# Attention on one core: key scores taken from three single banks in halves, query-score maxima taken over a pair of banks at once

### What is the reference?

```python
S, HD = 1024, 16
scores = einsum('bqhd,bkhd->bhqk', q, k) / sqrt(HD)      # 1024 x 1024 a head
attn = softmax(scores, axis=-1)
ctx = einsum('bhqk,bkhd->bqhd', attn, v)
```

### What was edited?

The key scores no longer use two pairs of banks but the three single banks 2, 3 and 4, each half of 512 columns with a semaphore count of its own, and ScalarE takes the exponential of each half in an operation of its own (two of 128x512 where there was one of 128x1024). The query scores use the pairs of banks 0-1 and 5-6, and VectorE takes the maximum of all 1024 columns in one operation, straight into MX; the 48 small reductions that joined the halves' maxima (L688), and their semaphore, are gone. TensorE issues the same products in another order: the half of a key score that precedes the value products is now one step's first half, and its second half comes first in the next pattern. The value products wait for each half's exponential rather than for the whole. The projection of the values at the start of a phase rotates through three banks rather than four. The diff, without the list of semaphore names:

```diff
...
@@ -171,7 +171,6 @@
         VC = at([P, NH, 8, HD], F32, 0)
         VS = at([P, 4, 8, VW], F32)
         KQ = [[at([KM, S], BF16) for _ in range(4)] for _ in range(2)]
-        MH = at([P, 4, 8, 2], F32)
         MX = at([P, 4, 8], F32)
         MR = at([P, 4, 8], F32)
         MS = at([P, 4, 32], BF16)
@@ -423,10 +422,10 @@
                         project(i, False).then_inc(sem("qk_projected"), 1)
 
         def project_v(pe, l, b):
-            if b >= 4:
-                pe.wait_ge(sem("v_evac"), b - 3)
+            if b >= 3:
+                pe.wait_ge(sem("v_evac"), b - 2)
             for k in range(DC):
-                last = pe.matmul(PS[:, 2 + b % 4, 0:D], XN[:, k, b * P:(b + 1) * P], wv[l][:, k, :], start=k == 0, stop=k == 1)
+                last = pe.matmul(PS[:, 2 + b % 3, 0:D], XN[:, k, b * P:(b + 1) * P], wv[l][:, k, :], start=k == 0, stop=k == 1)
             last.then_inc(sem("v_projected"), 1)
 
         def part(j, n):
@@ -498,11 +497,12 @@
 
         NV = 8 * NH
         ALEAD, BLEAD = 16, 2
-        SQ_BANK = (0, 1, 6, 0, 1, 6, 0, 1, 6, 0, 1, 6, 0, 1, 6, 1)
-
-        def sq_slot(x, half):
-            n = (2 * x + half) % 16
-            return SQ_BANK[n], next(back for back in range(1, 16) if SQ_BANK[(n - back) % 16] == SQ_BANK[n])
+        SQ_BANK = (0, 5)
+        SK_BANK = [2 + n % 3 for n in range(63)] + [3]
+
+        def sk_slot(x, half):
+            n = (2 * x + half) % 64
+            return SK_BANK[n], next(back for back in range(1, 64) if SK_BANK[(n - back) % 64] == SK_BANK[n])
 
         def steps(eng, body):
 
@@ -528,23 +528,23 @@
                 s, qb = x // 8 % 4, x % 8
                 if x % 8 == 0 and half == 0:
                     pe.wait_ge(sem(f"kq_{s}"), 96 * i + 96 * (x // 32 + 1))
+                if half == 0 and not (isinstance(i, int) and 32 * i + x < 2):
+                    pe.wait_ge(sem("max_part"), 32 * i + x - 1)
+                last = pe.matmul(PS[:, SQ_BANK[x % 2] + half, :], KQ[1][s][0:KA, qb * P:(qb + 1) * P],
+                                 KQ[0][s][0:KA, half * 512:(half + 1) * 512], start=True, stop=True)
+                if half == 1:
+                    last.then_inc(sem("sq_done"), 1)
+
+            def scores_k(i, x, half):
+                s, kb = x // 8 % 4, x % 8
+                if kb == 0 and half == 0:
+                    pe.wait_ge(sem(f"mrow_{s}"), 64 * i + 64 * (x // 32 + 1))
                 n = 2 * x + half
-                bank, back = sq_slot(x, half)
+                bank, back = sk_slot(x, half)
                 if not (isinstance(i, int) and 64 * i + n < back):
-                    pe.wait_ge(sem("max_part"), 64 * i + n - back + 1)
-                pe.matmul(PS[:, bank, :], KQ[1][s][0:KA, qb * P:(qb + 1) * P],
-                          KQ[0][s][0:KA, half * 512:(half + 1) * 512], start=True, stop=True).then_inc(sem("sq_done"), 1)
-
-            def scores_k(i, x):
-                s, kb = x // 8 % 4, x % 8
-                if kb == 0:
-                    pe.wait_ge(sem(f"mrow_{s}"), 64 * i + 64 * (x // 32 + 1))
-                if not (isinstance(i, int) and 32 * i + x < 2):
-                    pe.wait_ge(sem("k_taken"), 32 * i + x - 1)
-                for half in range(2):
-                    last = pe.matmul(PS[:, 2 + 2 * (x % 2) + half, :], KQ[0][s][:, kb * P:(kb + 1) * P],
-                                     KQ[1][s][:, half * 512:(half + 1) * 512], start=True, stop=True)
-                last.then_inc(sem("sk_done"), 1)
+                    pe.wait_ge(sem("k_taken"), 64 * i + n - back + 1)
+                pe.matmul(PS[:, bank, :], KQ[0][s][:, kb * P:(kb + 1) * P], KQ[1][s][:, half * 512:(half + 1) * 512],
+                          start=True, stop=True).then_inc(sem("sk_done"), 1)
 
             def values(i, x):
                 s, kb = x // 8, x % 8
@@ -552,8 +552,9 @@
                     pe.wait_ge(sem("vs_ready"), 4 * i + s + 1)
                     if not (isinstance(i, int) and 4 * i + s < 1):
                         pe.wait_ge(sem("o_evac"), 4 * i + s)
-                pe.wait_ge(sem("k_taken"), 32 * i + x + 1)
                 for j in range(4):
+                    if j % 2 == 0:
+                        pe.wait_ge(sem("k_taken"), 64 * i + 2 * x + 1 + j // 2)
                     last = pe.matmul(PS[VW * j:VW * (j + 1), 7, 0:S // 4], VS[:, s, kb, :], PR[:, x % 8, j * (S // 4):(j + 1) * (S // 4)],
                                      start=kb == 0, stop=kb == 7)
                 last.then_inc(sem("pv_done"), 1)
@@ -570,30 +571,32 @@
                 if a == ALEAD - BLEAD:
                     pe.wait_ge(sem("v_evac"), NB)
                 if a >= ALEAD - BLEAD:
-                    scores_k(0, a - (ALEAD - BLEAD))
+                    for half in range(2 if a < ALEAD - 1 else 1):
+                        scores_k(0, a - (ALEAD - BLEAD), half)
 
             def body(i, v0):
                 for x in range(0, 32, 2):
                     more_k = v0 is None or v0 + x + BLEAD < NV
                     more_q = v0 is None or v0 + x + ALEAD < NV
+                    scores_k(i, x + 1, 1)
                     if more_q:
                         scores_q(i, x + ALEAD, 0)
-                    if more_k:
-                        scores_k(i, x + BLEAD)
-                    if more_q:
                         scores_q(i, x + ALEAD, 1)
                     if more_k:
-                        scores_k(i, x + BLEAD + 1)
+                        scores_k(i, x + BLEAD, 0)
+                        scores_k(i, x + BLEAD, 1)
                     if more_q:
                         scores_q(i, x + ALEAD + 1, 0)
                         scores_q(i, x + ALEAD + 1, 1)
+                    if more_k:
+                        scores_k(i, x + BLEAD + 1, 0)
                     values(i, x)
                     values(i, x + 1)
 
             steps(pe, body)
 
-            pe.wait_ge(sem("max_part"), 2 * NV)
-            pe.wait_ge(sem("k_taken"), NV)
+            pe.wait_ge(sem("max_part"), NV)
+            pe.wait_ge(sem("k_taken"), 2 * NV)
             pe.wait_ge(sem("norm_done"), NH // 2)
             for j in range(4):
                 turn_cx(pe, j)
@@ -616,18 +619,18 @@
 
             def body(i, v0):
                 for x in range(32):
-                    act.wait_ge(sem("sk_done"), 32 * i + x + 1)
                     if not (isinstance(i, int) and 32 * i + x < 8):
                         act.wait_ge(sem("pv_done"), 32 * i + x - 7)
-                    act.activation(PR[:, x % 8, :].rearrange("p (a b) -> p a b", a=2),
-                                   PS[:, 2 + 2 * (x % 2):4 + 2 * (x % 2), :], ACT.Exp, scale=HD ** -0.5).then_inc(sem("k_taken"), 1)
+                    for half in range(2):
+                        act.wait_ge(sem("sk_done"), 64 * i + 2 * x + half + 1)
+                        act.activation(PR[:, x % 8, half * 512:(half + 1) * 512], PS[:, sk_slot(x, half)[0], :], ACT.Exp, scale=HD ** -0.5).then_inc(sem("k_taken"), 1)
                     if x % 8 == 1:
                         evac(i, x // 8 - 1)
 
 
             for b in range(NB):
                 act.wait_ge(sem("v_projected"), b + 1)
-                act.activation(VC[:, b // 8 * HEADS:(b // 8 + 1) * HEADS, b % 8, :], heads(PS[:, 2 + b % 4, 0:D]), ACT.Copy)\
+                act.activation(VC[:, b // 8 * HEADS:(b // 8 + 1) * HEADS, b % 8, :], heads(PS[:, 2 + b % 3, 0:D]), ACT.Copy)\
                    .then_inc(sem("v_evac"), 1)
             steps(act, body)
             evac(NV // 32 - 1, 3)
@@ -638,7 +641,7 @@
             def split_max(i, h):
                 s = h % 4
                 c = Chain(pool, sem("max_split"), 12 * i + 3 * h)
-                pool.wait_ge(sem("max_whole"), 4 * i + h + 1)
+                pool.wait_ge(sem("max_part"), 32 * i + 8 * (h + 1))
                 if not (isinstance(i, int) and 4 * i + h < 4):
                     pool.wait_ge(sem("max_turned"), 4 * i + h - 3)
                 m = [MS[:, s, 8 * n:8 * n + 8] for n in range(3)]
@@ -678,14 +681,11 @@
         def attn_dve(v, l):
             def reduce_max(i, x):
                 s, qb = x // 8 % 4, x % 8
-                for half in range(2):
-                    v.wait_ge(sem("sq_done"), 64 * i + 2 * x + half + 1)
-                    v.tensor_reduce(MH[:, s, qb, half:half + 1], PS[:, sq_slot(x, half)[0], :], AX, ALU.max).then_inc(sem("max_part"), 1)
-                if qb == 7:
-                    v.wait_ge(sem("max_part"), 64 * i + 2 * x + 2)
-                    if not (isinstance(i, int) and 32 * i + x < 32):
-                        v.wait_ge(sem("max_parts"), 4 * i + x // 8 - 3)
-                    v.tensor_reduce(MX[:, s, :], MH[:, s, :, :], AX, ALU.max).then_inc(sem("max_whole"), 1)
+                if qb == 0 and not (isinstance(i, int) and 32 * i + x < 32):
+                    v.wait_ge(sem("max_parts"), 4 * i + x // 8 - 3)
+                v.wait_ge(sem("sq_done"), 32 * i + x + 1)
```

(6 more changed lines are left out.)

### Where does the old version spend its time?

One profiled execution on the slowest core, in us unless ns is written; L12 is line 12 of the kernel. 1 busy time (PEld: TensorE's weight loads), 2 busy tenths in 40 slices (PEclk: granted clock), 3 DMA queues, 4 the chain that ended last, 5 costly groups with the idle time before them and its releaser, 6 DMA issues. The chain is left out here.

```text
span 1382.3 us, 23105 instructions
## 1 busy us (share of the span) xinstructions
PE 1160.3 (84%) x7632; PEld 674.2 (49%) x7632; DVE 758.6 (55%) x1683; ACT 648.0 (47%) x951; POOL 268.5 (19%) x460
## 2 busy tenths in 40 slices
PE   3789999999983999667458999999999986599993
PEld 2353333333382888631225333333336665488882
DVE  2689999999543000137468999999961135100003
ACT  3546666666730333136045666666674221233330
POOL 4331110011002344210022301111001000344431
PEclk9999999999975999978579999999999995699997
DMA  7122222222012566400113222222201011466665
GB/s 103 13 35 36 37 35 35 30 29 35 2 46 97 154 188 194 131 10 18 51 46 47 36 33 30 33 35 35 35 2 35 0 46 46 123 196 192 193 187 169
DMA packets 63253, 96.63 MB, mean 70 GB/s; under 512 B 21132, under 2 KB 41236, under 8 KB 62932
## 3 DMA queue, kind: packets, MB, share of 16 engines
q1 hardware_dynamic: 55972, 81.32, 25.9%
q0 software_dynamic: 7040, 13.90, 3.7%
q10 hardware_dynamic: 176, 0.59, 0.2%
HBM read 63.36 MB, written 13.24 MB: 55 GB/s over the span
## 5 line engine op out<-in xcount | busy, mean ns | idle before, releaser
L683 DVE TENSOR_REDUCE arena<-PS 128x1 f32<-128x512 f32 x768 | 488.3, 684 | 41.6 <-PE PS L535 41.3
L622 ACT ACTIVATE arena<-PS 128x1024 f32<-128x1024 f32 x384 | 372.0, 1021 | 144.2 <-PE PS L545 143.7
L535 PE MATMUL PS<-arena 96*128 96x512 bf16 x768 | 269.8, 384 | 29.1 <-DVE arena L683 20.9
L545 PE MATMUL PS<-arena 99*128 99x512 bf16 x768 | 228.2, 380 | 4.5 <-DMA arena<-arena 1.8
L557 PE MATMUL PS<-arena 128*32 128x256 f32 x3072 | 205.6, 385 | 0.3 <-ACT arena L622 0.3
L1070 DVE TENSOR_TENSOR arena<-PS,arena 128x384 f32<-128x384 f32 x34 | 19.0, 558 | 305.8 <-PE PS L1011 305.8
L535 PEld LDWEIGHTS PS<-arena 96*128 96x128 bf16 x768 | 74.0, 97 | 191.3 <-DVE arena L683 101.1
L1011 PE MATMUL PS<-arena 128*128 128x192 f32 x816 | 141.6, 331 | 1.6 <-DVE arena L1070 1.6
L1011 PEld LDWEIGHTS PS<-arena 128*128 128x128 f32 x816 | 131.7, 190 | 12.8 <-issue 12.8
L557 PEld LDWEIGHTS PS<-arena 128*32 128x32 f32 x3072 | 80.1, 109 | 106.1 <-issue 55.3
L1049 ACT ACTIVATE arena<-PS,arena 128x256 f32<-128x256 f32 x204 | 78.0, 481 | 86.4 <-PE PS L1001 86.4
(11 more groups left out here) (169 smaller groups left out, 1086.2 us busy)
## 6 DMA issues: line engine op xcount, KB each, us to landing
arena<-in_moe_w SPq DMA_DIRECT2D x68, 576.0 KB, 4.2
arena<-arena SPq DMA_DIRECT2D x96, 96.0 KB, 2.7
arena<-arena SPq DMA_DIRECT2D x96, 64.0 KB, 2.7
arena<-yrows SPq DMA_DIRECT2D x12, 384.0 KB, 5.4
arena<-in_moe_b SPq DMA_DIRECT2D x34, 96.0 KB
arena<-arena SPq DMA_DIRECT2D x96, 32.0 KB, 2.3
arena<-arena SPq DMA_DIRECT2D x192, 1.5 KB
xrows<-arena SPq DMA_DIRECT2D x2, 1536.0 KB, 6.6
```

The source lines that it names most:

```text
L535: pe.matmul(PS[:, bank, :], KQ[1][s][0:KA, qb * P:(qb + 1) * P], KQ[0][s][0:KA, half * 512:(half + 1) * 512], start=True, stop=True).then_ ...
L545: last = pe.matmul(PS[:, 2 + 2 * (x % 2) + half, :], KQ[0][s][:, kb * P:(kb + 1) * P], KQ[1][s][:, half * 512:(half + 1) * 512], start=Tru ...
L622: act.activation(PR[:, x % 8, :].rearrange("p (a b) -> p a b", a=2), PS[:, 2 + 2 * (x % 2):4 + 2 * (x % 2), :], ACT.Exp, scale=HD ** -0.5) ...
L683: v.tensor_reduce(MH[:, s, qb, half:half + 1], PS[:, sq_slot(x, half)[0], :], AX, ALU.max).then_inc(sem("max_part"), 1)
```

### How fast was the old version?

| What | Value |
|---|---|
| time, median of 3 | 1381.85 us |
| the profiled execution: its own time, its span | 1384.11 us, 1382.3 us |
| PE, DVE, ACT, POOL busy, share of the span | 84%, 55%, 47%, 19% |
| L683, VectorE maxima | 768 of them, 488.3 us |
| L622, ScalarE exponentials | 384 of them, 372.0 us |
| L535, L545, TensorE scores | 768 each, 269.8 us and 228.2 us |
| L557, TensorE values | 3072, 205.6 us |

### What was predicted before the run?

The prediction took VectorE to set the pace mid-attention, with TensorE close behind. From 1382 us it took 23 for full patterns, added 6 at the ends and took 3 at the starts: about 1362 us, range 1346 to 1381.

### What happened to the run time?

Faster: a run takes 1.5% less time than it did.

The changed kernel takes 1363.1 us (median of 4 runs, 1361.01 to 1364.35), against 1382.24 us for the kernel before in the same comparison: a ratio of 0.9848, 95% interval 0.9828 to 0.9869. It is 1.5% faster. The profiled execution has a span of 1362.5 us, 19.8 us less than before.

The account below looks back on a forecast made before the run.

Parts of the forecast that it names:

- The wide maximum: Query scores on VectorE: one maximum of 1024 columns for two of 512, with less joining, saves 0.25 us a pattern.
- only two buffers: Query scores: VectorE's bursts at a head's end against two buffers keep some of the gain; pattern expected at 2.86 us.
- VectorE sets the pace, at 2.99 us a pattern: Middle of each attention: VectorE, busy 36.5 of 40 us, limits the two-step pattern to 2.99 us, TensorE close behind.
- The predicted 0.13 us a pattern: Middle of each attention: 0.13 us less in each of 176 full patterns, 23 us.
- TensorE's own time of 2.75 to 2.80 us: TensorE per pattern: eight score products and the values take 2.75 to 2.80 us, so only about 0.2 us can be had.
- The idle time behind ScalarE's copy: VectorE waits for ScalarE's copy of the outputs, 13.0 us over 18 heads, and that stays.
- The prices of the new operations: VectorE's maximum of 1024 columns takes 1.17 us against 1.28 for two; ScalarE's exponential of 512 about 0.58 us.
- The end of each attention: Last 16 steps, without query scores: ScalarE sets the pace and loses 0.19 us a step, 6 us in all.
- The start: First 16 steps of each attention: gain 0.1 us each, 3 us in all.
- The strongest counter-case: ScalarE and three single banks leave TensorE waiting before values: pattern 3.05 us, kernel 1395 us; slower had 0.15.

### Why was the prediction right in its sum and wrong in its mechanism?

**The cause of the gain.** The kernel became faster mainly because the query scores have four banks of PSUM instead of three when VectorE falls behind. Once a head VectorE spends 1.03 us on normalising the outputs; with three banks TensorE's in-order stream ran into a held bank, and the value products behind it waited, so that this pattern of two steps took 3.73 us where the other three took 2.84. With the change it takes 3.22 us: 0.51 us less for each of some 44 full heads, 22.4 us, against 22.6 us measured over the middle of the two attentions. Of the 0.51 us, 0.39 came off the wait of a query score for a bank (0.64 to 0.25 us). The other 0.12 came off a wait of the first key score of a head for the DMA of its row maxima (0.23 to 0.11 us): in the new order this score comes later after the value products, 1.67 us rather than 1.23. That fits the smaller wait; the order with four query banks was not tried by itself. With the change but only three single query banks the kernel took 1412.4 us, and with a fourth bank and nothing else different 1355.69 us.

**The wide maximum is not the main source.** The prediction took its 23 us from VectorE's time: 0.25 us a pattern saved by one operation of 1024 columns in place of two, cut to 0.13 us because TensorE was close behind. This step fell. With the changed kernel's pairs of banks but maxima of 512 columns the kernel took 1370.45 us, some 7 us more than with the wide ones, so the width carries about a third of the gain in that arrangement. But four single banks with narrow maxima took 1355.69 us, faster than the change at 1363.1 us. The wide maximum needs both banks filled before it starts and holds both until it ends; that costs 15 us with narrow maxima (1370.45 against 1355.69 us), and the width wins back 7. The prediction had also counted the pairs of banks against the change, as "only two buffers" that keep some of the gain; they are four banks in place of three, and the larger part of the gain comes with them.

**"VectorE sets the pace, at 2.99 us a pattern" was misread.** 2.99 us came from 53.5 maxima in a window of 40 us, which counts operations that straddle its edges; the spacing of the value groups gives 12.26 us a head, 3.065 us a pattern. More important, an average hid the shape: three patterns in four ran at TensorE's 2.84 us before and after, and could gain nothing. The predicted 0.13 us a pattern was met (3.065 to 2.935 us), but as 0.51 us once in four. That the reasoning by averages gave the right number is luck in good part. TensorE's own time of 2.75 to 2.80 us was a little low: 2.84 measured, in kernels whose VectorE work differs, with scores 0.22 us apart and 0.31 us from the last score to the values.

**The idle time behind ScalarE's copy was misplaced.** The prediction spread 13.0 us of waiting over 18 heads. Over the whole kernel before, the same wait is 26.0 us in only 4 times, the longest 6.8 us; in the middle of the attention, from 180 to 340 us, it is zero. It is a matter of the phase's end and has no part in a head's time. The view of waits for VectorE of the kernel before (us in total, times, longest) shows it:

```profile
DVE arena L683 <- PE PS L535: 41.3, 136, 1.4
...
DVE arena L709 <- ACT arena L615: 26.0, 4, 6.8
```

**The prices of the new operations held, the saving did not.** The maximum of 1024 columns was put at 1.17 us: 453.2 us for 384 make 1.18. But the 0.638 us for one of 512 "in a row" was an average that includes maxima which stood alone. Where they follow one another at once they start 0.60 us apart, and those of 1024 columns 1.13 us. Twice 0.598 less 1.131 is 0.065 us of fixed time for one operation, where the prediction took 0.1, and a pattern saves about 0.17 us of VectorE's time with the joining reduction, not 0.25. The exponential of 512 was put at 0.58 us: 420.5 us for 768 make 0.55, 602 ns from start to end of one. The Trainium skill, in "VectorE: DVE Perf Modes", section on the TRN2 errata, gives a cycle table by which a PSUM source costs a fixed 120 cycles on VectorE at 0.96 GHz, thus, as an estimate, 1192 ns for 1024 columns and 658 ns for 512; the traces have means of 1214 and 684 ns, 22 and 26 ns above it.

**The end of each attention was right in size, by another way.** The prediction had the last 16 steps lose 3 us each time, since no query scores run and ScalarE paces them with exponentials in halves. The stretch from the last query score to the last values went from 16.8 to 19.7 us in each attention, 5.8 us in all against 6 predicted. But the four exponentials of a pattern take 2.06 us there, not the 2.32 of the prediction, and the pattern takes 2.40. In each pattern ScalarE waits 0.34 us for the first key scores after the values, and TensorE waits 0.26 us for one of the three banks:

```profile
362.19 2.06 ACT L626 ACTIVATE arena<-PS 128x512 f32<-128x512 f32 x4 [0.34 <-PE PS L546]
...
362.84 0.39 PE L546 MATMUL PS<-arena 99*128 99x512 bf16 x1 [0.26 <-ACT arena L626]
```

**The start gained less.** The first 16 steps were to save 3 us over both attentions; the stretch took 49.4 us before and 48.2 after. With the normalisation spread, which changes nothing there, it took 47.2, so the 1.2 us are hardly clear of the spread between traces.

**The strongest counter-case did not occur, but nearly so.** It was that three single key banks leave TensorE waiting for ScalarE and make a pattern 3.05 us. In the changed kernel's order of products this does not happen, and three patterns in four stay at 2.84. With three query banks and the query scores in their old place the patterns did take 3.05 us, and the kernel 1405.54 us, with TensorE waiting ahead of the last key score of the pattern rather than ahead of the values. The new order avoids the wait that giving up the fourth key bank brings, and in turn it needs the fourth query bank: without it the normal pattern is 2.94 us and the long one 4.01. Old order together with four query banks was not tried, so the parts' shares stay open for that pair.

**What remains after the change.** For 0.25 us a head, the burst itself. Spreading its three operations over three maxima brought the long pattern to 2.95 us and the kernel to 1357.93 us; on the kernel before, the same edit brought 1371.01 us from 1384.22. The wait for the row maxima is left by it, 0.11 and 0.22 us. The Trainium skill, in "Perfetto Trace Analysis", section "Optimization Strategy", says that "Consistent bubbles" on the engine that should be saturated can mean that there isn't enough PSUM for the next tile. Of the bubble of 0.89 us in every fourth pattern of TensorE 0.64 us was of that kind; it shrank to 0.25 us with the two pairs and to 0.06 with four single banks.

### What carries over to other kernels?

Look at the spacing of a repeated group before taking an average: a period of 2.84, 2.84, 2.84, 3.73 us asks for another remedy than one of 3.07 us. When an in-order engine meets a held buffer only after a burst elsewhere, one buffer more for that stream, or the burst cut in pieces, can give more than a cheaper operation does (here 57 us between three and four banks in the new order, 13 us for the spread burst in the kernel before, 7 us for the wider maximum). A buffer moved from one stream to another has to come with an order of work that suits both; in the middle of the attention three banks were free of cost for the key scores in one order and cost 0.2 us a pattern in another. And a bubble can have two waits in it: the profile's distances between single scores told them apart.

### What was not expected?

VectorE at 37.93 of 40 us busy ran a shorter head (11.44 us) than VectorE at 36.55 (12.26 us): a busy share of 91% had looked like the pace-maker and was not. And one maximum over two whole banks in a single operation cost 1.18 us of busy time (453.2 us for 384) against 1.24 us for two narrow ones with four single banks (477.7 us for 768), a saving of 0.06 us, not the 0.10 us that 0.638 us each in the kernel before suggested.
